# Four layers of gated cross-attention on one core: the quantised linear inside the attention of layer 2 moved by a quarter turn and into another PSUM bank

**Profiler page.** The page is one execution under the profiler, slowest core; times in us unless marked ns, Lnnn a source line. Parts: engine busy times, 40 slices in busy tenths (PEclk is TensorE's granted clock), DMA queues, the critical chain, the costliest instruction groups (busy, mean ns, idle before and its releaser), DMA issues. The chain is left out here.

```text
span 3135.9 us, 74670 instructions
## 1 busy us (share of the span) xinstructions
PE 2488.7 (79%) x28198; PEld 1774.6 (57%) x28198; DVE 1529.7 (49%) x4205; ACT 1398.1 (45%) x2024; POOL 997.5 (32%) x1066
## 2 busy tenths in 40 slices
PE   4788865537999699989999995988868888178883
PEld 2455443326888455557777773555535555167773
DVE  2555545443444377752222223777747888323332
ACT  2555533222333266655554553555536666034441
POOL 4444434662444212210000000111111355724444
PEclk9999986658999799989999997999979999589997
DMA  3101100115666412210000001111111121156667
GB/s 100 25 21 22 24 18 28 42 42 175 192 196 194 125 46 63 54 25 1 0 0 0 0 0 44 36 38 33 39 29 29 38 57 51 49 175 189 187 189 226
DMA packets 143783, 219.67 MB, mean 70 GB/s; under 512 B 27177, under 2 KB 94513, under 8 KB 143026
## 3 DMA queue, kind: packets, MB, share of 16 engines
q1 hardware_dynamic: 96930, 90.25, 11.2%
q10 hardware_dynamic: 29232, 90.37, 9.2%
q0 software_dynamic: 17408, 36.21, 3.3%
HBM read 157.48 MB, written 43.61 MB: 64 GB/s over the span
## 5 line engine op out<-in xcount | busy, mean ns | idle before, releaser
L1682 DVE TENSOR_REDUCE mx<-psS 128x16 f32<-128x1024 f32 x264 | 322.5, 1222 | 306.7 <-PE psS L1195 305.1
L696 POOL DMA_INDIRECT yg<-ysb,yidx x288 | 279.5, 970 | 418.8 <-DVE ysb L2224 189.7
L800 ACT ACTIVATE work<-psT 128x1024 f32<-128x1024 f32 x260 | 266.3, 1024 | 214.7 <-PE psT L1204 213.4
L794 ACT ACTIVATE work<-work 128x1024 f32<-128x1024 f32 x264 | 278.3, 1054 | 140.9 <-DVE work L1684 135.4
L1195 PE MATMUL psS<-kexp,qT 64*64 64x512 f32 x2112 | 301.3, 643 | 34.4 <-DMA kexp<-kT 23.1
L1684 DVE TENSOR_TENSOR work<-psS,mx 128x1024 f32<-128x1024 f32 x264 | 323.3, 1224 | 9.0
L470 POOL TENSOR_TENSOR ve<-mv,eps 128x4 f32<-128x4 f32 x85 | 17.0, 199 | 965.5 <-DVE mv L1658 963.3
L1204 PEld LDWEIGHTS psT<-ident,work 128*128 128x128 f32 x2080 | 238.1, 145 | 138.2 <-issue 80.3
L1204 PE MATMUL psT<-ident,work 128*128 128x128 f32 x2080 | 286.5, 282 | 2.2 <-ACT work L800 1.6
L1541 PEld LDWEIGHTS psY<-w_ffn,work 128*128 128x128 f32 x2016 | 247.6, 192 | 9.3 <-DVE work L2195 1.2
L1541 PE MATMUL psY<-w_ffn,work 128*128 128x128 f32 x2016 | 248.4, 275 | 1.6 <-DVE ysb L2218 1.0
(11 more groups left out here) (286 smaller groups left out, 4558.3 us busy)
## 6 DMA issues: line engine op xcount, KB each, us to landing
w_ffn<-in_wmoe ACTq DMA_DIRECT2D x72, 578.0 KB, 3.9
w_ffn<-in_wmoe ACTq DMA_DIRECT2D x72, 576.0 KB, 3.8
ctxT<-in_ctxT SPq DMA_DIRECT2D x76, 256.0 KB, 2.7
xin<-xg SPq DMA_DIRECT2D x144, 132.0 KB, 2.8
kexp<-kT SPq DMA_DIRECT2D x1152, 16.0 KB
gio<-yg SPq DMA_DIRECT2D x16, 512.0 KB, 4.0
work<-yg SPq DMA_DIRECT2D x16, 512.0 KB, 6.4
yg<-ysb,yidx POOLq DMA_INDIRECT x288, 3.1
```

The source lines that it names most:

```text
L696: e.indirect_dma_start(out=yg, out_offset=bass.IndirectOffsetOnAxis(ap=yidx[:, b, t:t + 1], axis=0), in_=ysb[:, b, t, :], in_offset=None, ...
L794: e.activation(sc[:, s % 2], sc[:, s % 2], ACT.Exp).then_inc(p_ok, 1)
L800: e.activation(pT[:, s % 2, :], psT[:, :], ACT.Copy).then_inc(pt_ok, 1)
L1682: e.tensor_reduce(mx[:, :], src, AX, ALU.max).then_inc(s_max, 1)
```

**Timings so far.**

| | before |
|---|---|
| time, median of 3 | 3123.79 us (3120.79 to 3130.46) |
| the profiled execution's own time | 3137.81 us |
| its span | 3135.9 us |
| PE busy | 2488.7 us (79%) |
| DVE busy | 1529.7 us (49%) |
| ACT busy | 1398.1 us (45%) |
| eviction of the linear (L867), first and last start | 2004.8 and 2301.0 us |

**Reference program.**

```python
# x, ctx: (128, 64, 128) f32; 16 heads of 8
def _L2_xattn_ref(q, k, v, mask, w_q, w_k, w_v, w_o):
    Q, K, V = (proj(q, w_q), proj(k, w_k), proj(v, w_v))
    scores = jnp.einsum('bhqd,bhkd->bhqk', Q, K) / jnp.sqrt(jnp.float32(D_K))
    scores = jnp.where(keep, scores, NEG)
    attn = jax.nn.softmax(scores, axis=-1)
    x = jnp.einsum('bhqk,bhkd->bhqd', attn, V)
    return merge_heads(x) @ w_o.T

def _L2_ffn_ref(x, weight, bias):
    x_mat = quantize_e4m3(x2d, SCALE).astype(jnp.float16)
    w_mat = quantize_e4m3(weight, SCALE).astype(jnp.float16)
    out2d = (x_mat @ w_mat.T).astype(jnp.float32) * (SCALE * SCALE)
    return out2d + bias
...
    x = x + jnp.tanh(g_xattn[2]) * _L2_xattn_ref(_layernorm(x), ctx_1024, ctx_1024, ...)
    x = x + jnp.tanh(g_ffn[2]) * _L2_ffn_ref(_layernorm(x), L2_ffn_weight, L2_ffn_bias)
```

**Patch.** The linear writes psQ in place of psX, and stands in the last quarter of the turn in place of the third. ScalarE's copy to 16 bits comes after the eviction of the keys in place of before it, and the eviction of the linear comes at the end of the turn, behind the inverse of the softmax's sums, in place of the start of the last quarter. The waits follow: `linear` waits for the eviction of the keys from psQ, the projection of values in the next turn waits for y16, and the transposes of x for the attention (`ln_t`) wait only for the rounding to 8 bits.

```diff
@@ ScalarE, y_out @@
-                    e.activation(y16[:, :], psX[:, :], ACT.Copy).then_inc(FQ["y16"], 1)
+                    e.activation(y16[:, :], psQ[:, :], ACT.Copy).then_inc(FQ["y16"], 1)
@@ ScalarE, turn @@
                         if s == 1 and inside:
                             q_out(lay, i, u + 1)
-                        if s == 3 and quantised:
-                            y_out(i, u)
                         if s == 3 and u + 2 <= CHUNKS:
                             xt(ATT[lay], i, u + 2)
...
                         if s == 0 and inside:
                             v_out(lay, i, u + 1)
+                        if s == 2 and inside:
+                            k_out(lay, i, u + 2)
                         if s == 2 and quantised:
                             to16(i, u)
-                        if s == 2 and inside:
-                            k_out(lay, i, u + 2)
                     if inside:
                         inverse(lay, i, u)
+                    if quantised:
+                        y_out(i, u)
@@ TensorE @@
                 def linear(i, u):
+                    if u >= CHUNKS:
+                        e.wait_ge(FQ["y16"], u - 3)
                     e.wait_ge(FQ["q16"], val(i, u, 1, -2))
+                    e.wait_ge(q_ev, val(i, min(u + 2, CHUNKS + 1), QUSES[lay], qbase(lay) + 1))
                     for t in range(LT):
-                        m = e.matmul(psX[:, t * D:(t + 1) * D], xq16[:, t * P:(t + 1) * P], wq16[:, :], start=True, stop=True)
+                        m = e.matmul(psQ[:, t * D:(t + 1) * D], xq16[:, t * P:(t + 1) * P], wq16[:, :], start=True, stop=True)
                     m.then_inc(FQ["y_ps"], 1)
...
                         if s == 3 and quantised:
-                            e.wait_ge(FQ["y16"], val(i, u, 1, -2))
+                            e.wait_ge(FQ["q8"], val(i, u, 1, -2))
                         if s == 3 and u + 2 <= CHUNKS:
                             ln_t(ATT[lay], i, u + 2)
                         if inside:
                             p_turn(lay, i, *ahead(u, s, 1))
                             weigh(lay, i, u, s)
+                        if s == 0 and inside and u >= 4:
+                            e.wait_ge(FQ["y16"], val(i, u, 1, -3))
                         if s == 0 and inside:
                             v_proj(lay, i, u + 1)
-                        if s == 2 and quantised:
-                            linear(i, u)
                         if s == 2 and inside:
                             k_proj(lay, i, u + 2)
+                        if s == 3 and quantised:
+                            linear(i, u)
                         if s == 3 and 0 < u <= CHUNKS:
                             out_proj(lay, i, u - 1)
```

**Effect.** Run time went down by 1.4%.

The changed kernel takes 3084.35 us (median of 4, 3081.38 to 3087.27), against 3126.32 us for the kernel before in the same comparison. The ratio is 0.9861, 95% interval 0.9847 to 0.9876: about 43 us less (39 to 48). The forecast subtracted from 3123.8 us, the median of the three times known then.

The account below looks back on a forecast made before the run. TensorE was taken to set the pace in layer 2's attention. Saving 1.9 to 2.2 us in each of 13 turns gives 25 to 29 us: 3123.8 - 26 = 3098 us, range 3088 to 3113.

Parts of the forecast that it names:

- The wait sets the pace, and the projection of keys will fill it: Layer 2 attention: TensorE waits 2.2 us a turn for ScalarE's 16-bit copy; the projection of keys can start at about 2136.4.
- The eviction fits into ScalarE's idle time, and the shared bank costs nothing: End of turn: y's 0.59 us eviction fits 1.13 us idle, ending about a microsecond before the projection of values needs the bank.
- The way to no gain that the forecast named: Late eviction delays probabilities and, through the shared bank, values: the 2.2 us return, plus 0.6 us in 13 turns, about 3132 us.
- Of the 2.2 us, 1.9 to 2.2 will be kept, 25 to 29 us: Layer 2 turns: 1.9 to 2.2 us saved in each of 13 turns (3 to 15), 25 to 29 us.
- VectorE took nothing back: VectorE, busy through most of two quarters of the turn, may take back some of the gain; no size given.
- The clock may give back a little more: TensorE after the wait: granted clock was 0.72 in one quarter, which may give back a little more; no size given.
- The bank: The linear's move from psX to psQ: no gain counted in the sum.
- The three last turns: Last three turns of layer 2's attention: counted as nothing.

**Why the direction was right and the size too small.**

The main cause of the gain is that TensorE no longer stands still for ScalarE's copy to 16 bits, and so no longer loses its full clock behind that pause. With the copy alone moved ahead in the kernel before, and the linear left in its old place and bank, the kernel took 3090.18 us, 36 of the 43 us. With the wait put back into the changed kernel, it took 3127.13 us, which is the time before.

Point by point:

- *The wait sets the pace, and the projection of keys will fill it.* Right. The 2.2 us a turn are gone, and the projection now starts 0.55 us after the start of the last multiplications of the weighing (2127.57 and 2127.02 us).
- *The eviction fits into ScalarE's idle time, and the shared bank costs nothing.* Right. The eviction ended at 2115.94 us, 1.65 us before the projection of values, and the copy of the probabilities behind it still waited 0.81 us for TensorE. The way to no gain that the forecast named, probabilities and values held up by this eviction, did not happen.
- *Of the 2.2 us, 1.9 to 2.2 will be kept, 25 to 29 us.* Right for the wait, a little small for the change. With the copy alone moved, a turn was 21.72 - 19.68 = 2.04 us shorter than a turn at full clock before; with the whole change it was 21.72 - 19.25 = 2.47 us, 32 us over 13 turns (the rest is the last point). VectorE took nothing back: it still waits 0.8 us a turn for scores (4.1 us before), and TensorE's multiplications waited for it 0.8 us in eleven turns together. TensorE's idle time in such a turn fell from 21.71 - 18.41 = 3.30 us to 19.25 - 18.38 = 0.87 us, by 2.43 us.
- *The clock may give back a little more.* This is the step that failed: the forecast had seen one quarter at a clock of 0.72 and gave the lower clock no term in its sum. The windows of single turns show seven turns of eleven at 0.93 and 23.1 to 23.4 us, and the others at 1.00 and 21.7 us: on average 22.66 - 21.72 = 0.94 us a turn, 12 us over 13 turns. With the pause filled by useless multiplications, and nothing else changed, every turn ran at full clock and lasted 21.7 us; layer 2 was 12 to 14 us shorter in the traces, and the whole kernel gained 6 and 11 us in two timings.
- *The bank.* The forecast gave the move from psX to psQ no gain. While the wait stands it has none: with the wait put back, turns at full clock lasted 21.69 us against 21.72. But once the wait is gone the old bank makes a new one: with only the copy moved, the transposes of x waited 0.4 us a turn for the linear's eviction, and a turn lasted 19.68 us against 19.25. That is 13 x 0.43 = 5.6 us, about what separates 3090.18 from 3084.35 us. This is the second term that the sum lacked; no run parts the bank from the later place of the linear.

The sum by turns, in this order: the clock 22.66 to 21.72, the wait 21.72 to 19.68, the bank and the place 19.68 to 19.25, together 3.41 us, 44 us over 13 turns; measured are 43 us (39 to 48). The forecast had 26 / 13 = 2.0 us a turn. Layer 2 as a whole is 46.6 us shorter in the traces. The three last turns, which the forecast counted as nothing, gave nothing: from the last weighing to layer 3 it is 26.83 us before and after.

The Trainium skill, "TensorE: Matmul & The Clock Gate", section "HAM oscillation — how this bites in real kernels", tells that waits between bursts of matrix multiplications, there for a DMA, bring the lower clock back. The traces agree in kind, with the half clock behind seven of eleven such waits. The waits that it tells of are longer; that the lower clock can follow one of 2.2 us is measured here.

**What to carry to other kernels.**

A pause of the engine that sets the pace is to be priced over many turns, with the granted clock of each: here a wait of 2.2 us cost 3 us a turn, because the clock fell behind most of the pauses. Look first at the order of calls on the engine that makes the late operand: moving one short copy ahead of a copy of the probabilities and an exponential gave 36 of the 43 us, with no new bank and no new place for the linear. And look for the wait that comes next once the first is gone, here 0.4 us a turn for a shared bank.

**What the runs showed of the hardware.**

More work made the kernel faster: nine useless 128x128 by 128x512 multiplications a turn raised TensorE's busy time to 20.4 to 20.5 us in a turn of 21.7 us, and the time fell by 0.2% and 0.36%, since the granted clock stayed at 1.00. The same pause did not always lower the clock: in the kernel before, a wait of 2.19 us was followed by half clock and a turn of 23.11 us, and the next one of 2.21 us by none and a turn of 21.7 us. No run shows why some pauses were spared; that stays open.
